# A decoder layer on eight cores: reordering its head and its tail

## The chip, the cores and the metric

One Trainium2 chip, eight cores, two dies of four. Each core computes 16 of the 128 sequences and has its own copy of the weights; nothing passes between cores. The metric is the device time of the slowest core in microseconds.

## What is computed

x and the context are 128 sequences of 64 positions with 128 channels, in float32. The reference, cut to its core:

```python
proj = x @ W_in;  raw, gate = split(proj)                  # 256 channels each
h = silu(causal_conv4(raw, conv_w) + conv_b)
ts, Bmat, C = split(h @ W_x, [64, 80])                     # 64, 16, 16
dt = softplus(ts @ W_dt + b_dt);  A = -exp(A_log)
state = exp(dt * A) * state + dt * Bmat * h                # scan over 64 positions
y = (sum(state * C) + h * D) * silu(gate)
x = layernorm(x + y @ W_out)
x = layernorm(x + attention16(x, ctx, mask, Wq..bv) @ Wo.T + bo)
x = layernorm(x + tanh(x @ w @ aux1 @ aux2 + bias))
```

## The kernel before

The 16 sequences are two half-batches g of eight sequences, 512 columns (sequence, position), with channels or channel-states on the 128 partitions. The program is written per engine (`@block.tensor`, `scalar`, `vector`, `gpsimd`, `sync`), each in its own fixed order; semaphores join them.

**Head.** TensorE transposes x (`xtr`), projects it (`raw0`, `raw1`, `gate0`, `gate1`), and spreads A's logarithm over the partitions (`arep`). ScalarE and VectorE make the convolution out of raw (`last_tap`, `earlier_taps`) and ScalarE's silu gives h. `ssp` is h times W_x; out of it come `dt0` and `dt1` (ScalarE's softplus in three turns, VectorE's `step_sizes`), and B and C. For the first steps, `hrep`, `dtrep` and `brep` spread h, dt and B over partitions with TensorE; for the others DMAs through SBUF and DRAM do (`spread_dt`, `spread_u`, `spread_b`, `spread_c`), in the order in which SP's queue has them.

**Recurrence.** 32 steps s, 16 for each half-batch; a step handles 2 x 128 channel-states. ScalarE computes exp(dt A) into PSUM (`exp_da`), GpSimd dbu = u B (`dbu_of`, u = dt h from `step_inputs`), VectorE the scan (two instructions, c = 0, 1), VectorE or GpSimd the product by C (`times_c`; `POOL_C` lists GpSimd's steps), and TensorE sums the states into y (`add_y`). Everything else is hung between the steps: `pieces(s)` of ScalarE and VectorE, and the table `WORK` for TensorE, whose entries (name, half-batch, PSUM bank) also set the order in which PSUM banks are claimed. The second half-batch's head and the first one's attention run here.

**Tail.** After the last step (`WORK[33]`), the second half-batch goes through output projection (`outp`), first normalisation, q (`qT`), scores (`sc0` to `sc3`), softmax, transposed probabilities (`pt`), values (`pv`), `atr`, `wo`, second normalisation (x2, `x2tr`), `ffn` and third normalisation; the first half-batch joins from `atr` on. Suffixes a and b are halves of the 512 rows. `KEEP_WARM` puts idle products ahead of a job, `BEGUN` starts a later job's sums early. Residuals and biases are TensorE's: `begin_rows` multiplies a row of ones by the bias and the identity by x1 into the bank that W_o's product then adds to:

```python
mm(bank[:, rows_in(part)], ones[:, :], bias..., start=True, stop=False)
if attention:
    rows_of(bank, x1[:, g, :, :], part)
```

Variances go from VectorE (`statistics`) to GpSimd (`deviation`, the power -1/2) and back; ScalarE applies the first half-batch's second and third normalisation, VectorE all others.

## Time and profile before

| | |
|---|---|
| median of 3 runs | 201.5 us (201.09 to 202.17) |
| profiled execution | 202.54 us |
| span of its slowest core, core 0 | 201.0 us (cores: 195.4 to 201.0) |
| busy share, TensorE, VectorE, ScalarE, GpSimd | 75%, 77%, 53%, 64% |
| first scan starts, last scan ends (core 0) | 27.69, 151.29 us |

All rows are of core 0, the slowest. In a timeline row stand the start in us, the duration in us, the engine (PE TensorE, PEld its weight loads, DVE VectorE, ACT ScalarE, POOL GpSimd, SP the queue), the line, the operation, output<-inputs, shapes and the number of instructions in the row, and in brackets how long the engine was idle before and what released it. A float32 product of TensorE has two records. Matmuls are pipelined, so rows overlap slightly.

### The profile page before, as it was taken

To read this page: it belongs to the slowest core of one execution; us is meant where nothing else is said; L and a number is where in the kernel's file an instruction comes from. 1 tells how busy PE (TensorE), PEld (TensorE's weight loads), DVE (VectorE), ACT (ScalarE), POOL (GpSimd) and SP (SyncE) were. 2 spreads that over 40 slices of the span, in tenths; PEclk is the share of its full clock that TensorE was granted. 3 is DMA by queue.
4 is the path that set the end of the run, shared out by engine and by line. 5 is a ranking of instruction groups with operands and counts; after the bars stand their busy time and mean duration, and the time that the engine had idled before them with its cause. 6 is when DMAs were issued, how large, how long until landed. Compare 5 with 4: busy or idle time off the path is not lost.

```text
span 201.0 us, 3307 instructions; the slowest of 8 cores (195.4 to 201.0 us)
## 1 busy us (share of the span) xinstructions
PE 151.1 (75%) x851; PEld 68.0 (34%) x856; DVE 154.8 (77%) x252; ACT 106.0 (53%) x172; POOL 128.3 (64%) x71
## 2 busy tenths in 40 slices
PE   4998799595649458586735997796579989998960
PEld 1742243131112212141702224234152743676530
DVE  5154589996895999998699999999995559844353
ACT  2467455834349973868544567475650046664210
POOL 1089434449999799999769999999961220041111
PEclk9999999969757979969696699999976999999555
DMA  5800289967956028961399300000110000001010
GB/s 103 211 11 0 65 147 207 182 201 126 212 129 163 5 26 214 252 158 23 88 265 206 83 2 0 0 3 14 22 21 0 0 5 0 0 3 43 9 29 26
DMA packets 15587, 16.36 MB, mean 81 GB/s; under 512 B 4809, under 2 KB 9362, under 8 KB 15570
## 3 DMA queue, kind: packets, MB, share of 16 engines
q1 hardware_dynamic: 15288, 16.13, 34.2%
q8 instruction: 8, 0.13, 0.3%
q14 instruction: 9, 0.07, 0.1%
q10 hardware_dynamic: 282, 0.02, 0.1%
HBM read 6.58 MB, written 0.66 MB: 36 GB/s over the span
## 4 chain that ended last, share of the span: by engine, by line
PE 30%; DVE 21%; issue 17%; POOL 14%; ACT 6%; SPq 5%; DMA 5%; DVEq 1%; POOLq 1%; ACTq 0%
POOL dbu L1233 9%; DVE st L990 8%; POOL st L1241 4%; SPq L301 4%; PE ps L448 3%; DVE st L998 3%; PE ps L612 3%; PE ps L570 3%; PE ps L655 3%; DMA b_rep<-bc_rows 3%; PE ps L441 2%; PE ps L601 2%; PE ps L594 2%; DMA x_in<-in_x_dram 2%; ACT ps L705 2%
## 5 line engine op out<-in xcount | busy, mean ns | idle before, releaser
L990 DVE TENSOR_TENSOR_SCAN st<-ps,dbu 128x512 f32<-128x512 f32 x64 | 74.6, 1207 | 6.4 <-ACT ps L705 3.8
L1233 POOL TENSOR_TENSOR dbu<-u_rep,b_rep 128x1024 f32<-128x1024 f32 x30 | 70.3, 2358 | 7.7 <-DMA u_rep<-u 5.9
L705 ACT ACTIVATE ps<-dt_rep,a_rep 128x504 f32<-128x504 f32 x60 | 40.5, 683 | 27.3 <-DVE st L990 26.8
L655 PE MATMUL ps<-st,ysel 128*32 128x512 f32 x128 | 31.0, 756 | 13.9 <-POOL st L1241 7.3
L1241 POOL TENSOR_TENSOR st<-st,c_rep 128x1024 f32<-128x1024 f32 x14 | 32.9, 2352 | 2.9 <-DVE st L990 2.9
L1259 POOL TENSOR_TENSOR rstd<-var_eps,minus_half 128x2 f32<-128x2 f32 (+1 forms) x9 | 7.2, 804 | 29.6 <-DVE var_eps L1015 29.6
L998 DVE TENSOR_TENSOR st<-st,ps 128x1024 f32<-128x1024 f32 x18 | 21.5, 1195 | 0.2 <-DVE st L990 0.2
L655 PEld LDWEIGHTS ps<-st,ysel 128*32 128x32 f32 x128 | 4.5, 118 | 32.4 <-issue 32.2
L693 ACT ACTIVATE prT<-ps 128x512 f32<-128x512 f32 x16 | 9.0, 593 | 10.0 <-PE ps L601 9.1
L601 PE MATMUL ps<-ident,pr 128*128 128x128 f32 x64 | 9.1, 279 | 5.3 <-DVE att L1055 3.8
L776 ACT ACTIVATE pr<-pr 128x1024 f32<-128x1024 f32 x8 | 8.5, 1058 | 5.3 <-DVE pr L1046 5.3
L1046 DVE TENSOR_TENSOR pr<-ps,nmax 128x1024 f32<-128x1024 f32 x8 | 9.8, 1225 | 0.8
L612 PEld LDWEIGHTS ps<-v_bd,prT 128*64 128x64 f32 x256 | 8.9, 148 | 3.8 <-issue 3.7
L601 PEld LDWEIGHTS ps<-ident,pr 128*128 128x128 f32 x64 | 6.8, 140 | 9.9 <-issue 9.8
L1041 DVE TENSOR_REDUCE nmax<-ps 128x16 f32<-128x1024 f32 x8 | 9.7, 1210 | 0.4 <-PE ps L594 0.3
L612 PE MATMUL ps<-v_bd,prT 128*64 128x18 f32 x256 | 9.7, 220 | 0.3 <-ACT prT L693 0.3
L1253 POOL TENSOR_TENSOR f<-x,f 128x512 f32<-128x512 f32 x1 | 1.3, 1267 | 12.5 <-ACT f L790 12.5
L522 PE MATMUL ps<-h,w_x 128*96 128x512 f32 x8 | 6.1, 852 | 4.3 <-DVE h L951 3.4
L714 ACT ACTIVATE ps<-c_rep 128x512 f32<-128x512 f32 x14 | 8.3, 590 | 1.6 <-DVE st L998 1.6
L505 PE MATMUL ps<-xTp,w_conv 128*128 128x512 f32 x16 | 9.1, 722 | 0.0
L594 PE MATMUL ps<-k_bd,qT 64*64 64x512 f32 x64 | 8.7, 614 | 0.4 <-ACT qT L795 0.4
L1217 POOL TENSOR_SCALAR w_conv<-w_conv 128x1024 f32<-128x1024 f32 x1 | 2.8, 2778 | 8.9 <-DMA x<-in_L_attn_conv_b_dram 8.9
(155 smaller groups left out, 240.4 us busy)
## 6 DMA issues: line engine op xcount, KB each, us to landing
dt_rep<-dt SPq DMA_DIRECT2D x16, 256.0 KB, 4.6
u_rep<-u SPq DMA_DIRECT2D x16, 256.0 KB, 5.2
c_rep<-bc_rows SPq DMA_DIRECT2D x8, 256.0 KB, 5.1
b_rep<-bc_rows SPq DMA_DIRECT2D x7, 256.0 KB, 5.0
x_in<-in_x_dram SPq DMA_DIRECT2D x2, 256.0 KB, 4.5
w_conv<-in_L_attn_conv_w_dram SPq DMA_DIRECT2D x1, 512.0 KB
ctx_in<-in_ctx_dram SPq DMA_DIRECT2D x2, 256.0 KB, 4.4
k_bd<-kT SPq DMA_DIRECT2D x32, 16.0 KB
```

The lines of the kernel that those rows point to most:

```text
L505: last = mm(bank, w_conv[:, tap, c * P:(c + 1) * P], xTp[:, g, :, tap:tap + S], start=False, stop=tap == KC - 1)
L594: last = mm(banks[half][b * S:(b + 1) * S, :], qT[heads, (2 * c + b) * S:(2 * c + b + 1) * S], k_bd[heads, 2 * c + b, :, :], start=False, ...
L601: last = nc.tensor.transpose(bank[:, i * P:(i + 1) * P], pr[:, c // 2 % 2, c % 2, i * P:(i + 1) * P], ident[:, :])
L612: last = mm(bank[b * S:(b + 1) * S, pair * 2 * VW:(pair + 1) * 2 * VW], src[:, (pair % 4) * P + b * S:(pair % 4) * P + (b + 1) * S], v_bd[ ...
L655: last = mm(ps[j * C32:(j + 1) * C32, Y_BANK, :], ysel[:, :], st[:, states(s), c * R:(c + 1) * R], start=False, stop=q == NQ - 1, skip_gro ...
L705: A(da[:, c, :].rearrange("p (b s) -> p b s", b=NB)[:, :, 1:], src.rearrange("p (b s) -> p b s", b=NB)[:, :, 1:], ACT.Exp, scale=a_rep[:, ...
L990: V.tensor_tensor_scan(st[:, states(s), c * R:(c + 1) * R], da[:, c, :], dbu[:, s % NDB, c * R:(c + 1) * R], 0.0, ALU.mult, ALU.add).then_ ...
L998: V.tensor_tensor(both, both, ps[:, C_BANK, :].unsqueeze(1).to_broadcast([P, 2, R]), ALU.mult).then_inc(cs_ready, 1)
L1041: V.tensor_reduce(nmax[:, i % 2, :], src, AX.X, ALU.max, negate=True).then_inc(max_ready, 1)
L1046: read_out(V.tensor_tensor(pr[:, i % 2, :, :].rearrange("p c (h s) -> p (c h) s", s=S), src, nmax[:, i % 2, :].unsqueeze(2).to_broadcast([ ...
L1233: Q.tensor_tensor(dbu[:, s % NDB, :].rearrange("p (c r) -> p c r", c=2), u_rep[:, first:first + 2, :], b_rep[:, q, :].unsqueeze(1).to_broa ...
L1241: Q.tensor_tensor(both, both, c_rep[:, q, :].unsqueeze(1).to_broadcast([P, 2, R]), ALU.mult).then_inc(cs_pool, 1)
```

## The change

In the head, TensorE runs eight warm products instead of five, then xtr, vec, one warm product, raw0; `arep` moves behind `ssp`, and `hrep0` behind `brep`. VectorE reduces A after copying ssp, and computes dt between the two h products. SP loads B's third quarter right behind the second. In the recurrence, dt and u of the second channel half come one step earlier (ScalarE's softplus, VectorE, GpSimd); the second half-batch's ssp copy, dt products and softplus come one step later, with the table load ahead of the copy. The last step copies C before its exp and multiplies each half by C behind its own scan. `outp` adds the first channel half as soon as that half of y is gated; for the second half-batch this stands ahead of `pt6`. In the tail, bo and the ffn bias lie in all 128 rows; GpSimd adds bo to x1, VectorE adds x1 to W_o's product (`add_residual`) and, for the first half-batch, the ffn bias; GpSimd applies the second and third normalisation of the first half-batch; the two outputs have their own buffers.

```diff
-HEAD: [("xtr", 0, 7), ("vec", 0, 6), ("arep", 0, 3), ("raw0", 0, 4), ("raw1", 0, 5), ...
-       ("gate1", 0, 3), ("gate0", 1, 0), ("gate1", 1, 1), ("ssp", 0, 6), ("hrep0", 0, 7), ("dt0", 0, 4),
-       ("brep", 0, 5), ("hrep1", 0, 3), ...
+HEAD: [("xtr", 0, 7), ("vec", 0, 6), ("raw0", 0, 4), ("raw1", 0, 5), ...
+       ("gate1", 0, 3), ("gate0", 1, 0), ("gate1", 1, 1), ("ssp", 0, 6), ("arep", 0, 3), ("dt0", 0, 4),
+       ("brep", 0, 5), ("hrep0", 0, 7), ("hrep1", 0, 3), ...
...
-7: [("dt0", 1, 7), ("dt1", 1, 4)],
+8: [("dt0", 1, 7), ("dt1", 1, 4)],
...
-KEEP_WARM = {("raw0", 0): ("raw0", 0, 2), ..., ("pt6", 0): ("pt6", 0, 3), ("pv3", 0): ("pv3", 0, 4), ...
-BEGUN = {("pt6", 1): ("woa", 1), ("pv3", 1): ("wob", 1), ("x2trb", 1): ("ffnb", 1)}
+KEEP_WARM = {("raw0", 0): ("raw0", 0, 1), ..., ("pv3", 0): ("pv3", 0, 4), ("atrb", 1): ("atrb", 1, 2), ...
+BEGUN = {("pt6", 0): ((1, "outpa"), (1, "outpb")), ("atrb", 1): ((1, "ffna"),), ("x2trb", 1): ((1, "ffnb"),)}
...
                 spread_b(0, 1)
+                spread_b(0, 2)
                 for pair in range(2):
                     spread_dt(0, 0, pair)
                     spread_u(0, 0, pair)
                 spread_c(0, 1)
-                spread_b(0, 2)
...
                 if s == 7:
+                    nc.scalar.preload_act_table_set("natural_log_exp_and_others")
+                if s == 8:
                     copy("ssp", 1, ssp[0:SSP, 1, :])
-                    nc.scalar.preload_act_table_set("natural_log_exp_and_others")
...
             early_inputs(0)
-            early_inputs(1)
             step_sizes(0, 0)
             step_inputs(0, 0)
+            early_inputs(1)
...
-            times_c(LAST - 1)
+            for c in range(2):
+                scan(LAST - 1, (c,))
+                dve.wait_ge(c_ready, copies(LAST // 2))
+                dve.wait_ge(scanned, 2 * LAST - 1 + c)
+                half = st[:, states(LAST - 1), c * R:(c + 1) * R]
+                V.tensor_tensor(half, half, ps[:, C_BANK, :], ALU.mult).then_inc(cs_ready, 1)
...
+            def add_residual(g, part=""):
+                dve.wait_ge(x1_biased, g + 1)
+                tiles = tiles_in(part)
+                ins = V.tensor_tensor(x1[:, g, tiles, :], rows("wo" + part, g)[:, tiles, :], x1[:, g, tiles, :], ALU.add)
+                read_out(ins, "wo" + part, g)
+                released(dve, "wo" + part, g)
...
+            def normalise(w, src, dst, done):
+                pool.wait_ge(rstd_ready[w], 1)
+                for i in range(NP):
+                    last = Q.tensor_scalar(dst[:, i, :], src[:, i, :], mv[:, w, i, 0:1], rstd[:, w, i:i + 1],
+                                           ALU.subtract, ALU.mult)
+                last.then_inc(done, 1)
...
+            add_bias(0)
             deviation(0, "a")
             deviation(0, "b")
             deviation(1)
+            normalise(1, x1[:, 0, :, :], x2, x2_ready)
+            add_bias(1)
             add_ffn(0)
             deviation(2)
             deviation(1, "a")
+            normalise(2, f, o[:, 0, :, :], o_ready[""])
             deviation(1, "b")
...
-DVE_WARM, DVE_ONES, DVE_SPREAD, DVE_VEC, DVE_A, DVE_ZERO, DVE_SKIP, DVE_CONSTS = 1, 5, 8, 11, 12, 14, 16, 22
-WARMING = 5
+DVE_WARM, DVE_ONES, DVE_SPREAD, DVE_VEC, DVE_ZERO, DVE_A, DVE_SKIP, DVE_CONSTS = 1, 5, 8, 11, 13, 14, 16, 22
+WARMING = 8
```

In the head, TensorE runs these before (`x` is where A's spreading matrix lies in L485 and the raw convolution vector in L474):

```order
L662 MATMUL ps<-warm 128x512 x5
L425 MATMUL ps<-ident,x_in 128x128 x4
L474 MATMUL ps<-ident,x 128x5 x2
L485 MATMUL ps<-a_log,x 128x32 x4
L463 MATMUL ps<-warm 128x512 x2
L480 MATMUL ps<-xTp,w_in 128x512 x2
```

and these in the changed kernel, with its line numbers:

```order
L668 MATMUL ps<-warm 128x512 x8
L429 MATMUL ps<-ident,x_in 128x128 x4
L483 MATMUL ps<-ident,x 128x5 x2
L469 MATMUL ps<-warm 128x512
L489 MATMUL ps<-xTp,w_in 128x512 x2
L429 MATMUL ps<-ident,x_in 128x128 x4
L520 MATMUL ps<-xTp,w_in 128x512 x4
L531 MATMUL ps<-h,w_x 96x512 x2
L494 MATMUL ps<-a_log,x 128x32 x4
L535 MATMUL ps<-ssp,w_dt 128x512
```

raw (L480, now L489) stands directly behind vec and one warm product; A's products (L485, now L494) stand between ssp and dt.

On GpSimd, at the start of the recurrence (h's early products, then dbu of steps 2 and on, u of the second half, and the first product by C), before:

```order
L1265 TENSOR_TENSOR dbu<-dbu,b_rep 128x512 x2
L1233 TENSOR_TENSOR dbu<-u_rep,b_rep 128x1024 x3
L1249 TENSOR_TENSOR u<-dt,h 128x512
L1233 TENSOR_TENSOR dbu<-u_rep,b_rep 128x1024
L1241 TENSOR_TENSOR st<-st,c_rep 128x1024
```

and changed:

```order
L1289 TENSOR_TENSOR dbu<-dbu,b_rep 128x512 x2
L1242 TENSOR_TENSOR dbu<-u_rep,b_rep 128x1024 x2
L1258 TENSOR_TENSOR u<-dt,h 128x512
L1242 TENSOR_TENSOR dbu<-u_rep,b_rep 128x1024 x2
L1250 TENSOR_TENSOR st<-st,c_rep 128x1024
```

u has moved ahead of dbu of step 4. On TensorE, between the end of the recurrence (the last sums of y, L655) and the first scores of the second half-batch (L594), before:

```order
L655 MATMUL ps<-st,ysel 32x512 x8
L425 MATMUL ps<-ident,att 128x128 x4
L430 MATMUL ps<-x_in,ident 128x256
L570 MATMUL ps<-w_out,yg 128x128 x4
L430 MATMUL ps<-x_in,ident 128x256
L570 MATMUL ps<-w_out,yg 128x128 x4
L441 MATMUL ps<-bias_row,ones 128x512
L430 MATMUL ps<-x,ident 128x512
L448 MATMUL ps<-wT,attT 128x128 x4
L425 MATMUL ps<-ident,x 128x128 x4
```

and changed (sums of y L661, scores L599):

```order
L661 MATMUL ps<-st,ysel 32x512 x8
L451 MATMUL ps<-w_out,yg 128x128 x4
L429 MATMUL ps<-ident,att 128x128 x4
L457 MATMUL ps<-wT,attT 128x128 x4
L429 MATMUL ps<-ident,x 128x128 x4
```

The identity products of x_in and the first channel half of W_out now stand ahead of these rows, before `pt6`; bias and x1 products (L441, L430) are gone.

## Rows read from the trace of the kernel before

**Rows 1.** Windows of core 0: busy us (x instructions) by engine, clock, DMA share, GB/s.

```profile
core 0: us, PE busy (x) PEld busy (x) DVE busy (x) ACT busy (x) POOL busy (x), PEclk, DMA share, GB/s
80.00:125.00 45.00, 32.06 (x185) 13.62 (x186) 41.81 (x51) 28.69 (x48) 42.05 (x20) 0.85 0.49 123
```

**Rows 2.** Timeline of the head: start us, us, engine, line, xrecords [idle before <-releaser].

```profile
1.87 2.29 PE L662 MATMUL ps<-warm 128*128 128x512 bf16 x5 [1.87 <-DVE warm L1117]
...
5.39 1.09 PE L425 MATMUL ps<-ident,x_in 128*128 128x128 f32 x4 [1.23 <-DMA x_in<-in_x_dram]
...
6.58 0.60 ACT L693 ACTIVATE xTp<-ps 128x512 f32<-128x512 f32 x1 [1.17 <-PE ps L425]
...
6.71 1.92 PE L485 MATMUL ps<-a_log,x 128*128 128x32 f32 x8
...
9.27 2.90 PE L480 MATMUL ps<-xTp,w_in 128*128 128x512 f32 x4
...
12.18 4.73 DVE L942 SCALAR_TENSOR_TENSOR prT<-ps,vec,prT 128x488 f32<-128x488 f32 x6 [2.69 <-PE ps L480]
...
12.45 3.60 PE L511 MATMUL ps<-xTp,w_in 128*128 128x512 f32 x8
...
17.77 1.07 PE L522 MATMUL ps<-h,w_x 128*96 128x512 f32 x2 [0.86 <-ACT h L728]
...
18.68 1.02 PE L490 MATMUL ps<-h,x 128*128 128x512 f32 x2
```

**Rows 3.** Timeline of VectorE at the end of the head.

```profile
22.71 1.29 DVE L966 TENSOR_TENSOR dbu<-ps,b_rep 128x512 f32<-128x512 f32 x2 [0.17 <-PE ps L490]
...
23.91 0.68 DVE L957 SCALAR_TENSOR_TENSOR dt<-ps,dt 128x512 f32<-128x512 f32 x1
```

**Rows 4.** Timeline of VectorE and GpSimd around steps 2 to 4.

```profile
40.34 0.80 DVE L1081 MEMSET v_bd<- 64x64 f32 x4
...
41.96 2.36 POOL L1233 TENSOR_TENSOR dbu<-u_rep,b_rep 128x1024 f32<-128x1024 f32 x1 [1.72 <-DMA b_rep<-bc_rows]
...
45.37 1.26 POOL L1249 TENSOR_TENSOR u<-dt,h 128x512 f32<-128x512 f32 x1 [1.05 <-DVE dt L957]
```

**Rows 5.** Timeline of ScalarE, VectorE, GpSimd around steps 7 to 9.

```profile
60.56 1.28 ACT L814 ACT_TABLE_LOAD   x1
...
62.71 2.34 DVE L990 TENSOR_TENSOR_SCAN st<-ps,dbu 128x512 f32<-128x512 f32 x2 [2.75 <-ACT ps L705]
...
68.61 2.36 POOL L1241 TENSOR_TENSOR st<-st,c_rep 128x1024 f32<-128x1024 f32 x1 [1.06 <-DVE st L990]
```

**Rows 6.** Step 18: VectorE (timeline), TensorE (chain of waits, no idle column), GpSimd (timeline).

```profile
96.44 2.32 DVE L990 TENSOR_TENSOR_SCAN st<-ps,dbu 128x512 f32<-128x512 f32 x2
...
96.67 3.66 PE ps L570 x16
...
102.24 1.04 POOL L1259 TENSOR_TENSOR rstd<-var_eps,minus_half 128x4 f32<-128x4 f32 x1 [2.94 <-DVE var_eps L1015]
```

**Rows 7.** Page, costliest groups: the copy of C | busy us, mean ns | idle before.

```profile
L714 ACT ACTIVATE ps<-c_rep 128x512 f32<-128x512 f32 x14 | 8.3, 590 | 1.6 <-DVE st L998 1.6
```

**Rows 8.** Tail: a window as in rows 1, and TensorE's groups by line, 155 to 201 us.

```profile
165.00:185.00 20.00, 19.33 (x220) 12.05 (x217) 13.33 (x32) 12.61 (x23) 2.98 (x3) 1.00 0.00 1
...
L441 PE MATMUL ps<-bias_row,ones 1*128 1x256 f32 (+1 forms) x12 | 6.1, 592 | 0.0
...
L430 PE MATMUL ps<-x,ident 128*128 128x256 f32 (+1 forms) x6 | 2.5, 502 | 0.0
```

**Rows 9.** Timeline of the tail's first normalisation of x2: GpSimd, ScalarE.

```profile
163.15 1.01 POOL L1259 TENSOR_TENSOR rstd<-var_eps,minus_half 128x4 f32<-128x4 f32 x1 [2.83 <-DVE var_eps L1015]
...
164.51 1.50 ACT L763 ACTIVATE x<-ps,rstd 128x128 f32<-128x128 f32 x4 [1.21 <-DVE rstd L1021]
```

**Rows 10.** Timeline of GpSimd and VectorE side by side in the head.

```profile
24.29 1.26 POOL L1265 TENSOR_TENSOR dbu<-dbu,b_rep 128x512 f32<-128x512 f32 x1 [2.85 <-ACT dbu L693]
...
25.12 0.99 DVE L962 TENSOR_TENSOR u<-dt,h 128x512 f32<-128x512 f32 x1 [0.52 <-DVE dt L957]
```

**Rows 11.** Line 1217, GpSimd's only tensor_scalar over a whole tile.

```profile
L1217 POOL TENSOR_SCALAR w_conv<-w_conv x1: 2778/2778/2778, 10.7 to 10.7; 128x1024 f32<-128x1024 f32 x1
```

More of the change, by code:

```diff
@@ L563, in work @@
                 if kind == "outp":
-                    rows_of(bank, x_in[:, g, :, :], part, True)
-                    for c in range(NH2):
-                        released(pe, f"y{c}", g)
-                    for i in PARTS[part]:
-                        for c in range(NH2):
-                            last = mm(bank[:, i * D:(i + 1) * D], yg[:, c, i * P:(i + 1) * P], w_out[:, c, :],
-                                      start=False, stop=c == NH2 - 1, skip_group_check=True)
-                    last.then_inc(work_ready, 1)
+                    if g == 0:
+                        begin_rows(name, g)
+                    released(pe, "y1", g)
+                    projected(bank, g, 1, part).then_inc(work_ready, 1)
                 if kind == "x1tr":
@@ L653, in add_y @@
                     for c in range(2):
+                        if s == LAST - 1 and c == 1:
+                            pe.wait_ge(cs_ready, products(s + 1, False) + 1)
                         j = first % N4 + c
@@ L804, in pieces @@
                 if s == 1:
-                    softplus(0, 1, 0)
-                    softplus(0, 1, 1)
-                if s == 2:
-                    softplus(0, 1, 2)
+                    for turn in range(3):
+                        softplus(0, 1, turn)
                     nc.scalar.preload_act_table_set("exp_and_others")
@@ L978, in early_dbu, with scan @@
                 read_out(last, f"dtrep{2 * s + c}", 0)
-            def scan(s):
+            def scan(s, halves=(0, 1)):
                 if s % 2 == 0 and s >= 2 * NST:
                     added(dve, s // 2 - NST)
-                for c in range(2):
+                for c in halves:
                     dve.wait_ge(exp_ready, s * 2 + c + 1)
@@ L1136, in _ @@
             assert count["consts"] == DVE_VEC
+            earlier_taps(0)
+            earlier_taps(1)
+            read_out(V.tensor_copy(ssp[0:SSP, 0, :], held("ssp", 0)[0:SSP, :]), "ssp", 0)
+            for g, name in ((0, "gate0"), (1, "gate1")):
+                released(dve, name, 1)
+                const(V.memset(da[:, g, :].rearrange("p (b s) -> p b s", b=NB)[:, :, 0:1], 0.0))
+            assert count["consts"] == DVE_ZERO
             settle()
@@ L1157, in _ @@
             early_inputs(0)
-            early_inputs(1)
             step_sizes(0, 0)
             step_inputs(0, 0)
-            for s in range(LAST):
+            early_inputs(1)
+            for s in range(LAST - 1):
                 scan(s)
@@ L1175, in _ @@
             sum_normalised(0, 1, "outp", x1[:, 1, :, :], "b")
-            statistics(1, rows("wo", 0))
-            norm_factors(1, 0)
+            add_residual(0)
+            statistics(1, x1[:, 0, :, :])
             less_maxima(1, 0)
```

196 lines of the change are left out of this document (99 added, 97 removed), and 8 rows, old and new, of the table WORK.

## Prediction

> **What bounds the kernel now.** I read the views from coarse to fine. The windows by engine come first: between 80 and 125 us VectorE is busy 41.81 and GpSimd 42.05 of 45 us, while TensorE has 32.06 [rows 1]. The 32 steps of the recurrence are therefore a chain of GpSimd (the products dbu and a part of the products by C) and VectorE (the scans), and a wait on either of the two is time of the kernel. So I next read the timeline of GpSimd for its idle gaps; between 32 and 145 us there are few, and each has one releaser. In the head (0 to 28 us) no engine is full. There the chain goes through TensorE, the convolution taps of VectorE, the softplus of ScalarE and back, and I read the timeline instruction by instruction. In the tail the windows show TensorE busy 19.33 of the 20 us from 165 to 185, at granted clock 1.00 [rows 8]: that stretch is bound by TensorE.
>
> **The head.** TensorE starts with five warm products in 2.29 us, 0.43 each and the last one's drain [rows 2]. Eight end near 5.45, and x's transposes now start at 5.39, released by x's load; so three more cost at most 0.1 and shift nothing later than this. Between the transposes and raw0 stand today A's eight products (1.92 us from 6.71, when vec's transposes are done) and two warm ones; raw0 starts at 9.27 [rows 2]. After the change one warm product (0.43) follows vec at 6.71, and ScalarE's copy of x, for which raw0 waits, ends at 7.18: raw0 starts near 7.3, 1.95 earlier. The taps of VectorE, which wait for raw0 (12.18 now), move with it. The second half of h then gates ssp (17.77), but TensorE must also have finished the gates, eight records from 12.45 in 3.60 us, 0.43 each, where raw0's and raw1's four took 2.90, mostly 0.85 each [rows 2]. So the engine ran at the lower of its two levels until raw1. raw 7.3 to 10.5, x's second transposes, gates at full level until 15 or a little later, the first half of ssp, the second: I take **-1.7** for ssp, bounds -2.8 (the clock rises before raw0, four records at 0.43) and +3.2 (below, rival four).
> A's products now stand behind ssp, in the place of the first h replicate (1.02 from 18.68 [rows 2]), while VectorE copies ssp. At the higher level they take about half of their 1.92: **+0.1**, bounds 0 and 0.9. Their reduction on VectorE falls into the wait before B's copy; no one needs it until the first exp.
> VectorE multiplies both h replicates by B in 1.29 us, and only then finishes the step sizes dt, at 23.91 [rows 3]. The change takes dt between the two: half of 1.29 is the upper bound, nothing the lower (if softplus were the later one). I take **-0.5**, since the idle ahead of the first product is only 0.17. b_rep of the third quarter is loaded ahead of dt instead of behind both u: SP issues it while it waits for dt anyway, and if dt were there first, dt would wait for that one issue.
>
> **The recurrence.** At the second step GpSimd waits 1.72 us for b_rep and then 1.05 for dt's second half, because the product u of that half stands behind dbu of step 4 [rows 4]. After the change dt's second half follows the memsets on VectorE (they end at 41.14, dt takes 0.68 as in [rows 3]). Then u runs at 41.95 for 1.26, dbu of step 4 for 2.36, and dbu of step 5 starts at 45.57 instead of 46.63: **-1.06**, bounds 0 and -2.77 (both gaps). Queued behind the earlier dt on VectorE is scan 3, 0.7 later; GpSimd does not wait for it there. The early b_rep is what lets dbu of step 4 follow u at once.
> At step 7 ScalarE waits for ssp of the second half-batch, then loads its table (1.28 us), and only then computes the exp that scan 8 needs: VectorE idles 2.75 [rows 5]. The change loads the table first and puts the copy a step later, behind that exp. Of the 2.75, GpSimd feels only the 1.06 that it waits for scan 9 at 68.61 [rows 5]; it is the fuller engine, so **-1.06**, bounds 0 and -2.75. What is late next is dbu, GpSimd's own work. The softplus of the second half-batch goes a step later with it; its dt is used at the same step as before, behind a scan.
> At step 18 GpSimd waits 2.94 us for the first normalisation's variance, which waits for the output projection, 16 records in 3.66 us behind y's second half [rows 6]. Half of them (the first half's channels) can now run before y's second half is gated: -1.83 at most. VectorE's scans of that step end at 98.76, 1.6 before the projection does, and the statistics cannot start sooner: **-1.6**; 0 is the lower bound, for a core whose wait here is short.
>
> **The tail.** Products of a row of ones with the biases take 6.1 us of TensorE in 12 records, of which the two for the last ffn halves stay (four records, some 2.4 us), and products of the identity with x1 take 2.5 [rows 8]. So 3.7 and 2.5, **6.2 us**, leave the engine that bounds this stretch; x's identity products and half of the last projection go into its idle time before y's last half, in the place of three warm products. GpSimd's sum of x1 and the bias (1.26 as u in [rows 4]) runs while TensorE adds up y. The biases are now loaded in 128 rows, with the other constants, long before their first use at step 20; I cost that at nothing. Against that stand three things. The last step copies C on ScalarE (0.59 [rows 7]) ahead of its exp, and its products by C wait for the scan twice: +0.6. The residual is added on VectorE, a 128x512 sum of about 0.68 as dt in [rows 3], in front of the first row maxima, and half of that again in the last block: +0.9. The second normalisation leaves ScalarE, where it took 1.50 from 164.51, for GpSimd, behind its power (163.15, 1.01) [rows 9]. GpSimd needs 1.26 for 512 columns [rows 4], a quarter or a little more for 128, so four take about 1.7. x2 is ready no earlier than now, while TensorE, rid of about 2 us of bias and x1 products ahead of it, would be there a microsecond earlier: +1.0. That leaves **-3.7**, bounds 0 and -6.2.
> VectorE's u, which reads two operands in SBUF, took 0.99 us while GpSimd ran, where dt of the same width with one operand in PSUM took 0.68 [rows 3, 10]. The Trainium skill (SBUF — State Buffer, Who interferes with whom) states that such a VectorE instruction and a GpSimd one that reads SBUF exclude each other, and the later one waits for the end of the other. By that rule the sums and normalisations moved to VectorE and GpSimd would block each other once each, an estimate of 1.7 us more, and the time would be 194.9.
>
> **Sum.** -1.7 +0.1 -0.5 -1.06 -1.06 -1.6 -3.7 = -9.5. The profiled execution took 202.54 us (its slowest core's span is 201.0), so 193.0. The median of the runs, 201.5, lies 1.0 below the profiled one; I do not subtract that again, because the 1.6 of step 18 is owed to this core's long wait. Forecast **193.0 us**.
>
> **Rivals.**
> *One, the recurrence gives nothing back.* VectorE is as full as GpSimd [rows 1]; if it becomes the bound, the 3.7 us of the three gaps turn into waits of GpSimd for scans: 196.7. Against it: its own 2.75 us gap also goes.
> *Two, the tail gives nothing.* TensorE becomes shorter, but x2 on GpSimd, the sums on VectorE and their mutual blocking set the pace: 196.7. For it: VectorE has 13.33 of 20 us there already [rows 8]. Both together: 200.4.
> *Three, slower.* GpSimd's normalisation: a 128x128 tensor_scalar with operands per partition has no row. The only tensor_scalar there took 2.78 us for 1024 columns [rows 11], by width 0.35, at worst the whole 2.78. TensorE executes in order and x2's transposes stand before the third scores, so each further microsecond of the four stops it; the third normalisation sits before the last half's power on the same queue and costs the same again. With d us each the loss beyond my 0.43 is about 8 x (d - 0.43); it turns the gain of 9.5 into a loss from d = 1.6. At 2.78 the time is 193.0 + 18.8 = 211.8.
> *Four, the head gains nothing*, because TensorE stays at its lower level until the gates are done: raw 3.4, transposes 1.05, gates 6.8 and ssp 3.4 from 7.3 end near 22 instead of 18.84, +3.2 instead of -1.7: 197.9. For it: the first eleven microseconds of today are at that level; against it: TensorE now has no gap ahead of the transposes.
>
> **How the numbers follow.** Forecast 0.49, rival one 0.18, two 0.14, both 0.06, three 0.07, four 0.06. The range should leave out no more than both and three: it goes from 190.0 (the head's -2.8 and 2 us more of the tail's bound) to 198.5 (rivals one, two and four with half a microsecond to spare). About 0.5%, 1 us, can be told from no change here. Under 200.5 lie the forecast, one, two, four and half of both: faster 0.90. Half of both lies within: 0.03. Slower is rival three: 0.07.
>
> **What would show it.** raw0 at 7.3 to 7.5 us and the taps near 10.2; first scan near 25.5; no gap of GpSimd for b_rep, and a single one for dt before step 4; VectorE without a gap at scan 8; GpSimd's wait at step 18 under 1.5 us; end of the last scan 5 to 6 us earlier; in the tail four GpSimd normalisations of 0.3 to 0.6 us, TensorE waiting for x2 about 1 us, and the last division 8 to 9 us earlier than now. Wrong is the forecast if the gaps of GpSimd reappear as waits for scans, if a normalisation takes over 1 us, or if raw0 starts after 8 us.

## The result and the profile after

The changed kernel takes 200.51 us (median of 20 runs, 198.46 to 201.98), the kernel before 201.91 (20 runs): ratio 0.9895, 95% interval 0.987 to 0.992. It is faster by 1%, not by the 4.7% that the forecast of 193.0 lies under the 202.54 it starts from, and the time lies outside its range, which ended at 198.5. The profiled execution took 199.4 us; its slowest core is now core 4 with 197.9 us, and core 0, whose rows the prediction used, has 195.8 after 201.0.

The table gives the ends of stages on the timelines, in us. "Scan 12" is the end of the twelfth step's scan, "gate" the start of the last product of y with its gate.

| | x's transposes | first scan | scan 12 | scan 13 | scan 20 | gate | last division | last normalisation ends |
|---|---|---|---|---|---|---|---|---|
| before, core 0 | 5.39 | 27.69 | 75.19 | 79.39 | 104.44 | 154.92 | 185.35 | 198.81 |
| changed, core 0 | 5.33 | 25.22 | 68.75 | 77.88 | 100.56 | 151.19 | 179.80 | 193.58 |
| changed, core 4 | 5.09 | 23.67 | 67.98 | 77.12 | 99.79 | 150.89 | 181.14 | 195.67 |

On core 0 the change is 6.44 us ahead at scan 12, more than the 4.2 that the terms up to there add up to. One step later 1.51 of it is left. So the first thing to read is that step; below, VectorE and then GpSimd of core 4:

```profile
69.01 0.68 DVE L956 SCALAR_TENSOR_TENSOR dt<-ps,dt 128x512 f32<-128x512 f32 x1
69.61 5.16 DVE L1071 COPY pr<-bv 128x128 f32<-128x128 f32 x1
74.69 0.18 DVE L1072 TENSOR_SCALAR maskneg<-maski 128x64 bf16<-128x64 int32 x1
74.80 2.32 DVE L989 TENSOR_TENSOR_SCAN st<-ps,dbu 128x512 f32<-128x512 f32 x2
```

```profile
68.81 2.36 POOL L1242 TENSOR_TENSOR dbu<-u_rep,b_rep 128x1024 f32<-128x1024 f32 x1
71.12 1.27 POOL L1258 TENSOR_TENSOR u<-dt,h 128x512 f32<-128x512 f32 x1
72.35 2.34 POOL L1242 TENSOR_TENSOR dbu<-u_rep,b_rep 128x1024 f32<-128x1024 f32 x1
77.32 2.36 POOL L1250 TENSOR_TENSOR st<-st,c_rep 128x1024 f32<-128x1024 f32 x1 [2.63 <-DVE st L989]
```

The copy of bv over 128 columns, a line that the change does not touch, takes 5.16 us of VectorE. It ends at 74.77, 0.08 after the third of three GpSimd instructions that follow each other without a gap; then GpSimd itself stands still for 2.63, for a scan that stands behind the copy. On seven cores the copy takes 5.15 or 5.16, on core 1 1.62. In the kernel before (VectorE, then GpSimd, core 0) it had run into a hole:

```profile
76.83 0.21 DVE L1066 COPY pr<-bv 128x128 f32<-128x128 f32 x1
```

```profile
74.47 2.36 POOL L1233 TENSOR_TENSOR dbu<-u_rep,b_rep 128x1024 f32<-128x1024 f32 x1
77.17 1.27 POOL L1249 TENSOR_TENSOR u<-dt,h 128x512 f32<-128x512 f32 x1 [0.34 <-DVE dt L957]
```

GpSimd was idle from 76.83 to 77.17, just when the copy came. What closed this hole of 0.34 us is the part of the change that loads the table ahead of ssp's copy and puts the copy, its dt products and softplus a step later: VectorE no longer waits 2.75 for scan 9, so its dt is ready well before GpSimd asks for it (on core 4 dt ends at 69.69, u starts at 71.12). Below, ssp_early takes this part back, and the hole is there again.

The other rows of the changed kernel that answer to those shown before, core 4. The head, TensorE (as [rows 2]):

```profile
6.67 1.96 PE L489 MATMUL ps<-xTp,w_in 128*128 128x512 f32 x4 [0.41 <-ACT xTp L699]
...
9.27 3.60 PE L520 MATMUL ps<-xTp,w_in 128*128 128x512 f32 x8
```

raw0 starts at 6.67 and the four records take 1.96, not 2.90: TensorE is at its higher level during raw already, here and on all eight cores. Steps 2 to 4, VectorE and GpSimd (as [rows 4]):

```profile
35.39 1.51 DVE L1082 CAST identb<-ident 128x128 bf16<-128x128 f32 x1
```

```profile
34.46 2.35 POOL L1242 TENSOR_TENSOR dbu<-u_rep,b_rep 128x1024 f32<-128x1024 f32 x1 [3.47 <-DVE st L989]
38.58 1.26 POOL L1258 TENSOR_TENSOR u<-dt,h 128x512 f32<-128x512 f32 x1 [1.76 <-DVE dt L956]
```

b_rep is no longer waited for, and of the 1.72 and 1.05 before, one gap of 1.76 for dt is left before step 4, as forecast. (The 3.47 ahead of the dbu before it stands where the kernel before waited 2.78 for u_rep.) The cast of the identity is a second case of the copy: it starts while dbu runs and ends at 36.90, 0.09 after it. In the kernel before it had done the same, from a later start (VectorE, core 0; the dbu beside it ended at 40.24):

```profile
39.41 0.92 DVE L1077 CAST identb<-ident 128x128 bf16<-128x128 f32 x1
```

Step 18, GpSimd (as [rows 6]):

```profile
97.59 1.04 POOL L1283 TENSOR_TENSOR rstd<-var_eps,minus_half 128x4 f32<-128x4 f32 x1 [1.68 <-DVE var_eps L1014]
```

The tail: windows by engine (as [rows 8]; core 0, 155 to 185 us, first the kernel before, then the changed one; last core 4 of the changed one, 165 to 170 us), then core 4's GpSimd, TensorE and VectorE around x2 (as [rows 9]):

```profile
155.00:185.00 30.00, 28.59 (x272) 17.87 (x270) 19.07 (x60) 14.83 (x28) 5.38 (x6) 1.00 0.01 1
...
155.00:185.00 30.00, 22.17 (x247) 14.40 (x247) 20.42 (x59) 12.10 (x21) 11.54 (x14) 1.00 0.01 1
...
165.00:170.00 5.00, 5.00 (x30) 2.18 (x24) 2.45 (x2) 2.23 (x4) 0.00 (x0) 0.66 0.02 3
```

```profile
160.49 3.14 POOL L1275 TENSOR_SCALAR x<-x,mv,rstd 128x128 f32<-128x128 f32 x4 [0.18 <-POOL rstd L1283]
...
183.87 3.14 POOL L1275 TENSOR_SCALAR ctx_in<-f,mv,rstd 128x128 f32<-128x128 f32 x4
186.97 0.72 POOL L1283 TENSOR_TENSOR rstd<-var_eps,minus_half 128x2 f32<-128x2 f32 x1
```

```profile
163.77 0.63 PE L429 MATMUL ps<-ident,x 128*128 128x128 f32 x4 [1.90 <-POOL x L1275]
...
164.76 1.61 PE L599 MATMUL ps<-k_bd,qT 64*64 64x512 f32 x8
166.30 1.97 PE L606 MATMUL ps<-ident,pr 128*128 128x128 f32 x8
```

```profile
166.49 1.23 DVE L1046 TENSOR_REDUCE nmax<-ps 128x16 f32<-128x1024 f32 x1 [1.56 <-PE ps L599]
```

TensorE is busy 22.17 of these 30 us, where it had been busy for 28.59 before. What was taken from it has become waiting: the gaps of over 0.3 us behind the end of the recurrence add up to 11.84 us on core 0, against 2.33 before. The longest is the wait for x2, behind GpSimd's four normalisations of 3.14 us. After that wait core 4's TensorE falls to a mean granted clock of 0.66 between 165 and 170 us, so for a part of it to its lower level (eight transposes take 1.97 where core 0's take 1.09), and the core loses 1.64 us against core 0 from the gate to the last division. That is most of why core 4 is the slowest. The other seven cores had the same wait, 1.88 to 1.90, and kept 1.00, so what brings the fall is not shown. Behind the last division the changed kernel is slower than before: 14.57 us to the end in the median of the cores, against 13.46.

In executions of tail_loaded, outp_whole, best1, bits_on_gpsimd, x2_behind_again and best2 some cores ran the whole program at a mean granted clock of 0.74 to 0.79; of these kernels only what undisturbed cores show is used, and of their ratios only best2's.

### The profile page after: what moved, and what is told of

Its sections match the earlier page's. It is cut to its first block, busy times and chain, and to the rows that moved or that the text cites. A ratio compares the mean times of both kernels' runs of the same rounds, so it can differ in the third digit from the quotient of the medians.

```text
span 197.9 us, 3293 instructions; the slowest of 8 cores (193.4 to 197.9 us)
## 1 busy us (share of the span) xinstructions
PE 142.1 (72%) x843; PEld 62.6 (32%) x843; DVE 161.6 (82%) x255; ACT 103.1 (52%) x164; POOL 137.0 (69%) x81
## 4 chain that ended last, share of the span: by engine, by line
DVE 31%; PE 23%; issue 19%; POOL 13%; ACT 8%; DMA 3%; DVEq 1%; POOLq 1%; SPq 1%; ACTq 0%
DVE st L989 12%; POOL dbu L1242 7%; DVE st L997 4%; ACT ps L711 3%; PE ps L606 3%; DMA u_rep<-u 3%; POOL st L1250 3%; DVE pr L1071 3%; PE ps L617 2%; PE ps L535 2%; PE ps L457 2%; PE ps L661 2%; DVE stats L1008 2%; DVE prT L941 2%; PE ps L599 2%
## 5 line engine op out<-in xcount | busy, mean ns | idle before, releaser
L661 PE MATMUL ps<-st,ysel 128*32 128x512 f32 x128 | 30.3, 730 | 15.3 <-DVE st L997 10.0
L997 DVE TENSOR_TENSOR st<-st,ps 128x1024 f32<-128x1024 f32 x17 | 20.3, 1195 | 0.0
L661 PEld LDWEIGHTS ps<-st,ysel 128*32 128x32 f32 x128 | 4.4, 117 | 32.7 <-issue 32.5
L606 PE MATMUL ps<-ident,pr 128*128 128x128 f32 x64 | 10.0, 298 | 3.5 <-DVE att L1060 3.5
L617 PE MATMUL ps<-v_bd,prT 128*64 128x18 f32 x256 | 8.9, 212 | 2.5 <-ACT prT L699 2.3
L429 PE MATMUL ps<-ident,x 128*128 128x128 f32 x16 | 3.6, 339 | 9.4 <-DVE x L1021 7.5
L606 PEld LDWEIGHTS ps<-ident,pr 128*128 128x128 f32 x64 | 7.6, 151 | 7.8 <-issue 7.7
L617 PEld LDWEIGHTS ps<-v_bd,prT 128*64 128x64 f32 x256 | 8.3, 138 | 5.6 <-issue 5.6
L599 PE MATMUL ps<-k_bd,qT 64*64 64x512 f32 x64 | 9.6, 672 | 0.4 <-ACT qT L791 0.4
```

What stands on the lines that cost most here:

```text
L599: last = mm(banks[half][b * S:(b + 1) * S, :], qT[heads, (2 * c + b) * S:(2 * c + b + 1) * S], k_bd[heads, 2 * c + b, :, :], start=False, ...
L606: last = nc.tensor.transpose(bank[:, i * P:(i + 1) * P], pr[:, c // 2 % 2, c % 2, i * P:(i + 1) * P], ident[:, :])
L617: last = mm(bank[b * S:(b + 1) * S, pair * 2 * VW:(pair + 1) * 2 * VW], src[:, (pair % 4) * P + b * S:(pair % 4) * P + (b + 1) * S], v_bd[ ...
L661: last = mm(ps[j * C32:(j + 1) * C32, Y_BANK, :], ysel[:, :], st[:, states(s), c * R:(c + 1) * R], start=False, stop=q == NQ - 1, skip_gro ...
L997: V.tensor_tensor(both, both, ps[:, C_BANK, :].unsqueeze(1).to_broadcast([P, 2, R]), ALU.mult).then_inc(cs_ready, 1)
```

## The experiments

**First: is it the copy, and what does it wait for?** The theory "blocked copy" (VectorE stands still inside the copy until GpSimd pauses) against a recurrence with full engines, and against slow memory.

copy_on_scalar:

```diff
+                    A(bv_cols, bv[:, 0:1].to_broadcast([P, P]), ACT.Copy).then_inc(bv_ready, 1)
-                V.tensor_copy(bv_cols, bv[:, 0:1].to_broadcast([P, P])).then_inc(bv_ready, 1)
```

> The changed kernel, with the copy of bv into 128 columns (5.15 us on VectorE on seven cores, 1.62 on core 1; 0.21 before) made by ScalarE instead. Theory, blocked copy: VectorE waits inside that copy until GpSimd pauses, and nothing else hides there. VectorE loses the 5 us, scans 13 to 32 end 4.5 to 5 us earlier than in the changed kernel, and the time falls by about that: 195.5 to 196.5, 0.97 of the kernel before. Rival, full engines: the recurrence is bound by VectorE and GpSimd anyway, the 5 us come back as waits for GpSimd's dbu and the time stays near 200. Rival, crowded memory: whatever reads SBUF at that moment is slow; then ScalarE's copy takes some microseconds too, and the exp behind it comes late.

199.61 us, ratio 0.9903 (0.9877 to 0.9929): 0.9 us under the changed kernel, not the 4 to 5 expected. By the time alone the full engines had it, until VectorE's timeline was read (core 0; ScalarE's copy first):

```profile
67.82 0.29 ACT L822 ACTIVATE pr<-bv 128x128 f32<-128x128 f32 x1
```

```profile
71.03 5.10 DVE L1072 TENSOR_SCALAR maskneg<-maski 128x64 bf16<-128x64 int32 x1
```

ScalarE's copy needs 0.29 us, so the memory is not slow. The next instruction on VectorE, the mask from SBUF to SBUF, 0.18 us before, has inherited the whole wait, 5.09 to 5.13 on all eight cores. The wait belongs to the place, not to the copy.

copy_ahead_of_dt:

```diff
-                    step_sizes(1, 1)
                     attention_constants()
+                    step_sizes(1, 1)
```

> The changed kernel, with the same copy still on VectorE, but put ahead of the second step-size sum dt, for whose product u GpSimd has to wait. Theory, blocked copy: GpSimd now runs dry behind the one dbu that is under way, so the copy ends within 0.1 us of that dbu's end and takes 2.0 to 2.4 us instead of 5.15; GpSimd gets a gap of about 0.8 us before u. The time falls by 2 to 3 us against the changed kernel, to 197.5 to 198.5. Rival, crowded memory: the copy still takes about 5 us, since the same transfers run, and the time does not fall.

197.27 us, ratio 0.979 (0.9751 to 0.9829), 3.2 us under the changed kernel, where 2 to 3 were expected. VectorE, then GpSimd, core 0:

```profile
68.96 2.22 DVE L1071 COPY pr<-bv 128x128 f32<-128x128 f32 x1
71.11 0.18 DVE L1072 TENSOR_SCALAR maskneg<-maski 128x64 bf16<-128x64 int32 x1
```

```profile
68.75 2.35 POOL L1242 TENSOR_TENSOR dbu<-u_rep,b_rep 128x1024 f32<-128x1024 f32 x1
72.15 1.26 POOL L1258 TENSOR_TENSOR u<-dt,h 128x512 f32<-128x512 f32 x1 [1.05 <-DVE dt L956]
```

The copy ends 0.08 behind the one dbu, as expected, 2.20 to 2.23 us on all cores, and the mask slips through GpSimd's gap in 0.18.

before_copy_later (the copy behind scan 14 in the kernel before):

```diff
+                if s == 13:
+                    V.tensor_copy(bv_cols, bv[:, 0:1].to_broadcast([P, P])).then_inc(bv_ready, 1)
```

> The kernel before, with only this copy put two steps later, behind scan 14 (end 82.70 us), where GpSimd had no gap from 78.40 on. Theory, blocked copy: it takes 4 to 7 us there instead of 0.21, until GpSimd runs out of scans or dbu buffers; it ends within 0.1 us of the end of a GpSimd instruction; the time rises by 3 to 6 us, to 205 to 208. Rival, something else in the change makes the copy slow (transfers, a moved step): 0.2 us as before, and the time is unchanged, 201.5 to 202.

202.65 us, ratio 1.0049 (1.0026 to 1.0072). The expectation of 4 to 7 us missed: the copy took 0.62 or 0.63, and the time rose by 0.5%, not by 3 to 6 us. VectorE, then GpSimd, core 0:

```profile
82.57 0.63 DVE L1101 COPY pr<-bv 128x128 f32<-128x128 f32 x1
```

```profile
80.76 2.35 POOL L1242 TENSOR_TENSOR st<-st,c_rep 128x1024 f32<-128x1024 f32 x1
83.07 4.68 POOL L1234 TENSOR_TENSOR dbu<-u_rep,b_rep 128x1024 f32<-128x1024 f32 x2
```

It was held, three times its 0.21, and again until 0.09 behind the end of a GpSimd instruction, but it got in between two that follow each other closely. Core 1 of the changed kernel shows the same (1.62, then the mask 1.27), and so does core 4 of norms_on_scalar (the mask, 1.56). So a wait can end at each boundary between GpSimd instructions, or last across two of them. What decides between the two was not found.

no_sbuf_copies (the mask on GpSimd as well):

```diff
-                const(V.tensor_scalar(maskneg[:, :], maski[:, :], 0, NEG, ALU.is_equal, ALU.mult))
+                    Q.tensor_scalar(maskneg[:, :], maski[:, :], 0, NEG, ALU.is_equal, ALU.mult).then_inc(mask_ready, 1)
```

> The changed kernel without either of the two small VectorE instructions from SBUF to SBUF at step 11: bv's copy on ScalarE, the mask (an integer comparison, 128x64) on GpSimd itself, behind its second u. In copy_on_scalar the mask took over the wait of the copy (5.1 us where the changed kernel had 0.18). Theory, blocked copy: now nothing is left to be blocked, scan 13 ends 3.4 us behind scan 12 instead of 9.1, and the time is 195.0 to 196.0, 5 us under the changed kernel (200.5). Rival, full engines: the wait turns up at the next step or as GpSimd's wait for scans, and the time stays above 198.

196.17 us, ratio 0.9724 (0.9687 to 0.9761). Scan 13 ends 3.96 behind scan 12 instead of 9.13, and GpSimd does the mask in 0.45. The run that differs by the blocked instruction alone is copy_on_scalar: 199.61 to 196.17, 3.4 us, and 3.3 of it lie between first and last scan (medians of the cores, 124.31 and 120.99). So the wait of 5.1 us costs 3.4; the rest is won back later. The 4.3 between the changed kernel's 200.5 and 196.2 also hold a head that was 1.05 faster in this profile (18.91 against 19.96), which the edit does not touch. The rival of full engines, under which the whole wait would have come back, falls.

**Second: what the parts of the change are worth,** each undone on no_sbuf_copies.

u_late:

```diff
-                if s == 2:
+                if s == 3:
                     step_sizes(0, 1)
...
-                if s == 2:
+                if s == 3:
                     step_inputs(0, 1)
```

> As no_sbuf_copies, with dt and u of the second channel half back at step 3 (VectorE and GpSimd), one part of the change undone. Theory of the prediction: GpSimd's gap in front of u is back, 1.06 us more than no_sbuf_copies. Rival, VectorE is the bound of steps 2 to 12: GpSimd's gap costs nothing, within 0.3 us at scan 12.

198.41 us, ratio 0.9832 (0.9784 to 0.9881). At scan 12 the cores are 1.3 us later behind the first scan. GpSimd's gap before u grows from 1.76 to 2.82, by exactly the 1.06 of the prediction, and VectorE waits 1.58 for dbu behind it (both core 2, GpSimd first):

```profile
41.67 1.26 POOL L1258 TENSOR_TENSOR u<-dt,h 128x512 f32<-128x512 f32 x1 [2.82 <-DVE dt L959]
```

```profile
45.35 2.34 DVE L992 TENSOR_TENSOR_SCAN st<-ps,dbu 128x512 f32<-128x512 f32 x2 [1.58 <-POOL dbu L1242]
```

The last scans end 1.4 us later behind the first ones (median of the cores 122.38 against 121.00). The time rose by 2.2; the slowest core of the profiled execution also had a late head (22.33 us to the first scan), which the edit does not touch.

ssp_early (ScalarE's copy of ssp back ahead of its table load, at step 7, with its dt products and softplus a step earlier):

```diff
                 if s == 7:
+                    copy("ssp", 1, ssp[0:SSP, 1, :])
                     nc.scalar.preload_act_table_set("natural_log_exp_and_others")
-                if s == 8:
-                    copy("ssp", 1, ssp[0:SSP, 1, :])
...
```

> As no_sbuf_copies, with the second half-batch's ssp copy back at step 7 ahead of the table load, and its dt products and softplus a step earlier, one part of the change undone. Theory, VectorE is the bound there: its gap of 2.75 us ahead of scan 9 is back in full, 2.5 to 2.8 us more than no_sbuf_copies at scan 12. The prediction's own figure was 1.06, what GpSimd feels. Rival: no effect, under 0.3 us, because VectorE waits for dbu later anyway.

197.25 us, ratio 0.9777 (0.9727 to 0.9826). VectorE's gap is back in full, and so is GpSimd's hole in front of the second u (core 0, VectorE first; the hole is 0.34 or 0.35 on all cores):

```profile
58.14 2.34 DVE L987 TENSOR_TENSOR_SCAN st<-ps,dbu 128x512 f32<-128x512 f32 x2 [2.75 <-ACT ps L713]
```

```profile
72.60 1.28 POOL L1253 TENSOR_TENSOR u<-dt,h 128x512 f32<-128x512 f32 x1 [0.34 <-DVE dt L954]
```

Scan 9 ends 5.09 behind scan 8 instead of 2.35. Scan 12 ends 2.8 later and the last scan 1.7 (medians of the cores, from the first scan): VectorE is the bound here, and gets part of it back later. The time rose by 1.1, with overlapping intervals. So the part that wins 2.8 us at scan 12 is the one that closes the hole which the copy had used.

outp_whole (both channel halves of the projection behind y's second half):

```diff
-                    if g == 0:
-                        begin_rows(name, g)
                     released(pe, "y1", g)
+                    if g == 0:
+                        begin_rows(name, g)
```

> As no_sbuf_copies, with the first half-batch's output projection whole again behind y's second half, one part of the change undone. Theory of the prediction: 1.6 us more, on the cores where GpSimd's wait for the variance at step 18 was long; there the wait grows from 0.9 to about 2.7. Rival, VectorE is the bound: its gap ahead of the statistics (0.98) grows by what the projection comes later, up to 1.8, on every core, and the time by 1.5 to 1.8. Second rival: both engines have work to spare by then and catch up, under 0.4.

199.32 us, which is not read (see above). On core 1, VectorE ahead of the statistics waits 3.26, in no_sbuf_copies 0.96; from scan 13 to scan 20 it needs 2.3 us more there, 2.0 on core 0, and 2.5 and 1.8 of that are left at the last scan. VectorE of outp_whole, core 1:

```profile
95.21 0.89 DVE L1011 BATCH_NORM_STATS2 stats<-ps 128x6 f32<-128x128 f32 x4 [3.26 <-PE ps L452]
```

head_undone (the old order of TensorE and VectorE in the head, five warm products):

```diff
-        HEAD: [("xtr", 0, 7), ("vec", 0, 6), ("raw0", 0, 4), ("raw1", 0, 5), ...
+        HEAD: [("xtr", 0, 7), ("vec", 0, 6), ("arep", 0, 3), ("raw0", 0, 4), ("raw1", 0, 5), ...
...
-WARMING = 8
+WARMING = 5
```

> As no_sbuf_copies, with the head's order of before: A's eight products ahead of raw0 with two warm products, five warm products at the start, VectorE's reduction of A ahead of the taps, the first h product ahead of dt; dt between the h products and B's third quarter early are kept. Theory of the prediction: raw0 starts 1.95 us later and the first scan 1.6 later; time 1.6 more. Theory from the spans of the cores: TensorE also reaches the higher clock later in the old order, so the first scan starts 22.3 us behind x's arrival on most cores instead of 18.6 to 20.7, and the time rises by 2 to 3 us. Rival: the gain of the head is swallowed by the first waits for u_rep; under 0.5 us at scan 6.

198.9 us, ratio 0.9859 (0.9829 to 0.9888), 1.35% more than no_sbuf_copies, 2.7 us. From x's transposes to the first scan the cores need 21.70 in the median, in no_sbuf_copies 18.91, in the kernel before 22.30.

warming_five (the new order, five warm products; on x2_behind_scores below):

```diff
-WARMING = 8
+WARMING = 5
```

> As x2_behind_scores, with five warm products at the start instead of eight. They end near 4.2 us, x's transposes start near 5.2, so TensorE has a gap of about a microsecond there again. Theory, the head's gain is the order alone: raw0 still starts 1.7 us behind x's transposes and the first scan stays 18.6 to 20.7 us behind them; the time is within 0.5 us of x2_behind_again. Rival, the clock: TensorE reaches its higher level later, the records of raw and the gates take 0.85 instead of 0.43 for longer, and the first scan comes 1.5 to 3 us later on most cores; the time rises by as much.

197.21 us, ratio 0.9736 (0.9681 to 0.979), and 20.2 us to the first scan against 18.95. So of the head's 2.8 the order gives 1.5 and the three warm products at most 1.25. That second figure is loose: the median of the same eight-product head lies between 18.7 and 20.05 in the other profiles, and bits_on_gpsimd and best2, which differ by the three products alone, have 19.96 and 19.99. TensorE, core 1 of warming_five, shows by what means they act: four records of raw in 3.21 (3.75 on six other cores, 1.96 on one), where eight warm products mostly leave 1.96.

```profile
4.87 1.09 PE L430 MATMUL ps<-ident,x_in 128*128 128x128 f32 x4 [0.70 <-DMA x_in<-in_x_dram]
...
6.90 3.21 PE L490 MATMUL ps<-xTp,w_in 128*128 128x512 f32 x4
```

**Third: why the tail gave so little.**

norms_on_scalar (on copy_on_scalar: both normalisations of the first half-batch back on ScalarE, with VectorE's `norm_factors`):

```diff
-            normalise(1, x1[:, 0, :, :], x2, x2_ready)
...
-            normalise(2, f, o[:, 0, :, :], o_ready[""])
```

> As copy_on_scalar, and the two normalisations of the first half-batch that GpSimd took over (3.14 us each for four blocks) go back to ScalarE, with their factor -mean/deviation made by VectorE, as in the kernel before. Theory, GpSimd's normalisation sets the tail's pace: TensorE's wait of 1.9 us for x2 falls to about 0.7, the power of the last half (0.7 us late behind the third normalisation) comes at once, and the time is 1.0 to 2.0 us under copy_on_scalar. Rival, TensorE was no longer the bound of the tail: the wait moves to the scores and the row maxima, and the time is within 0.5 us of copy_on_scalar.

199.09 us, ratio 0.9868 (0.9837 to 0.9898), 0.5 less than copy_on_scalar: the rival's figure. TensorE's wait for x2 fell to 1.58 on four cores and to 0.80 on four.

x2_behind_scores (on no_sbuf_copies):

```diff
-("x2tr", 0, 7), ("sc2", 1, 4),
+("sc2", 1, 4), ("x2tr", 0, 7),
```

> As no_sbuf_copies, and in the tail TensorE's transposes of x2 stand behind the third scores instead of ahead of them. Theory, order of the tail: TensorE no longer stands still 1.9 us for GpSimd's normalisation, VectorE's third row maxima lose their 1.56 us gap, and no core drops to the lower clock between 165 and 170 us (one to three cores did, 1.65 us each): 1.5 to 3 us under no_sbuf_copies. Rival: the tail is set by the chain through softmax (VectorE, ScalarE, TensorE in turn) and the 1.9 us only moves to the next wait: less than 0.5 us.

195.31 us, ratio 0.9678 (0.9635 to 0.9722), against 196.17. From the last scan to the last division the median is 29.31 instead of 30.34; VectorE runs from the second to the third row maxima without a gap, and TensorE's wait is down to 0.90 (core 0):

```profile
158.48 0.59 PE L592 MATMUL ps<-maskneg,identb 128*128 128x512 bf16 x2 [0.90 <-DVE pr L1054]
159.00 1.09 PE L601 MATMUL ps<-k_bd,qT 64*64 64x512 f32 x8
160.02 0.66 PE L430 MATMUL ps<-ident,x 128*128 128x128 f32 x4
```

The order cost 1.0 us by this, 0.9 in the time, with overlapping intervals; the expected 1.5 to 3 was too much.

tail_loaded (on x2_behind_scores: nine more idle products in the tail):

```diff
+("pv2", 1): ("pv2", 1, 2), ("pv3", 1): ("pv3", 1, 2), ("woa", 1): ("woa", 1, 1),
+("wob", 1): ("wob", 1, 1), ("x2tra", 1): ("x2tra", 1, 2), ("ffna", 1): ("x2trb", 1, 1)
```

> As x2_behind_scores, with nine more idle products (0.43 us each at the higher clock, 3.9 us together) on TensorE in the tail: two each ahead of the third and fourth values and of the first x2 transposes of the last half-batch, one each ahead of both last W_o products and the first ffn product. Prediction's reading, TensorE bounds the tail: 3 to 4 us more, back to 198.5 to 199.5. Theory from the trace, TensorE waits 10 to 12 us in the tail since the change and the chain goes through softmax and the normalisations: at most 0.7 more, and up to 1 less where the products hold the higher clock behind 180 us.

The two parts of the tail take 29.30 and 13.91 us in the median, in x2_behind_scores 29.31 and 14.21: 3.9 us of work more on TensorE cost nothing there, so TensorE no longer bounds the tail. (The run's 197.45 us is not read, see above.)

**Fourth: towards a better version.** best1 and bits_on_gpsimd take VectorE's cast of the identity and four memsets (0.80) to GpSimd's idle time ahead of step 2; best1 also splits GpSimd's third normalisation; x2_behind_again repeats a kernel; best2 is bits_on_gpsimd with five warm products.

```diff
-            def attention_bits():
-                const(V.tensor_copy(identb[:, :], ident[:, :]))
...
+            Q.tensor_copy(identb[:, :], ident[:, :]).then_inc(mask_ready, 1)
```

> As x2_behind_scores, with VectorE's cast of the identity (0.8 to 1.0 us, stretched from 0.22 by GpSimd) and the four memsets of v_bd (0.80) moved to GpSimd's idle time ahead of step 2, and GpSimd's third normalisation split in two halves around the last half's power. Theory, VectorE is the bound of the recurrence and each microsecond taken from it counts: 1.5 to 1.8 us by scan 6, 0.5 in the last block; 193 to 194. Rival: steps 2 to 4 wait for u_rep's DMAs, so VectorE's microseconds there are free; 0 to 0.5.

> As x2_behind_scores, with VectorE's cast of the identity and its four memsets of v_bd on GpSimd, ahead of step 2. Theory, VectorE is the bound of the recurrence from step 3 on: scan 6 ends 1.7 to 1.9 us earlier behind scan 1, all of it is kept to scan 32, and the time is 1.3 to 1.9 us under x2_behind_again. Rival: later waits (scan 8 on for ScalarE or dbu) take it back; under 0.5 us at scan 32.

> The same kernel as x2_behind_scores, for the comparison on one chip: 195 to 196, ratio to the kernel before 0.965 to 0.972.

> As bits_on_gpsimd, with five warm products at the start instead of eight. Theory, the eight products bring the low clock: no core under 0.8 mean granted clock in any run, and the time is 1 to 2 us under warming_five (197.2, ratio 0.9736): 195 to 196. Rival, the low clock comes with VectorE's and GpSimd's fuller recurrence or by chance: two or more cores under 0.8 again, time 198 to 200.

On core 3 of best1 (clock 0.898) scan 6 ends 17.74 us behind scan 1, on core 0 of x2_behind_scores 19.72, and scan 32 116.24 against 117.97: VectorE's time there counts in full, and 1.7 of the 2.0 is kept. best1's split brought nothing to be seen. In time best1 with 199.5 us, x2_behind_again with 201.2 and best2 with 197.1 (medians) missed their expectations; bits_on_gpsimd's 199.35 lies 1.85 under x2_behind_again as expected, but both had cores under a mean granted clock of 0.8. x2_behind_again is the kernel that had taken 195.31, so its 5.9 us more are not the program's. best2 has the ratio 0.9628 (0.9553 to 0.9702), the lowest of all; its interval overlaps that of x2_behind_scores, and both beat the changed kernel. Which of the two is better is open. Its expectation of no core under 0.8 failed, so the low clock does not hang on the three warm products alone; what brings it stays open.

## Why the prediction was wrong

By its terms, with core 0 of both kernels:

- **Head: -2.1 forecast, -2.4 on core 0** (from x's transposes to the first scan), -1.6 to -3.7 on the others and -3.4 in the median of no_sbuf_copies. raw0 at 6.67 to 7.24 is the forecast; the missed part is that three more warm products bring the higher level before raw, a case that stood in the bound of -2.8. Rival four was wrong.
- **u and dt, ssp and table load: -2.12 forecast, -3.97 between the first scan and scan 12.** Right in kind, too small in size at this point. The step that was mis-sized is "Of the 2.75, GpSimd feels only the 1.06": the term went by GpSimd because that engine looked fuller, and ssp_early shows VectorE's whole gap, 2.8, at scan 12. u_late shows 1.3 for the other term, and the two add up to 4.1. Of ssp's 2.8, 1.7 are left at the last scan and 1.1 in the time: that the time comes near the 1.06 is luck.
- **The blocked copy: 0 forecast, +4.93** (lead 6.44 at scan 12, 1.51 at scan 13). This is the step that failed: the change was costed by the instructions it moves, and closing the engines' gaps was booked as pure gain. The ssp term itself closed GpSimd's gap of 0.34 at 76.83, and that gap had a user, VectorE's copy. At the end the wait costs 3.4 us (copy_on_scalar against no_sbuf_copies). Half of the warning stood in the trace of the kernel before: the copy in 0.21 inside that hole, and the cast of the identity, of the same size, in 0.92 beside dbu. That the cast needs only 0.22 alone was seen on core 2 of the changed kernel, after the result.
- **Step 18: -1.6 forecast, 2.0 to 2.3 when it is undone in outp_whole.** The changed kernel is also 2.4 faster than before between scans 13 and 20 on core 0, but that is no measure of it: no_sbuf_copies, with the same projection and no blocked copy, needs 25.03 there, the kernel before 25.05. In the changed kernel GpSimd had run ahead during the copy, and VectorE then goes through without a wait.
- **The recurrence as a whole:** the forecast added its three gaps up to 3.7 and let them stand to the end. Even without the blocked copy the lead behind the first scan falls from 3.9 at scan 13 to 2.6 at the last scan on core 0, and to 1.0 in the median of the cores. That is the mechanism of rival one, in part.
- **Tail: -4.3 behind the gate forecast (with the last step's +0.6, -3.7), -1.5 measured;** the last step itself cost nothing (3.88 ahead at scan 20, 3.73 at the gate). "This stretch is bound by TensorE" was true of the kernel before only. Once the products were gone, TensorE was no longer the bound, as tail_loaded shows; the chain of scores, row maxima, exp and transposes that took its place is read from the timelines. GpSimd needs 0.785 us per normalisation, not 0.43. By rival three's formula that costs 2.8 us, just what the tail missed; but norms_on_scalar, which takes the normalisations from GpSimd, gained only 0.5, so this agreement is chance. Rival two was right that the tail gives less, but neither x2 on GpSimd (0.5) nor the mutual blocking (0.17, below) is the larger part.

In sum, core 0 ended 5.2 us earlier. Without the blocked copy (no_sbuf_copies) core 0 ends at 191.7, 9.3 earlier, near the 9.5 of the forecast, but by luck: there the head gave 3.7 instead of 2.1, the recurrence 2.6 instead of 3.7 and what follows it 3.0 instead of 3.7. The time is the slowest core's, and the forecast followed the core that was the slowest before: no_sbuf_copies takes 196.17 us, and the slowest core of its profile, core 5, 194.0. In the changed kernel's profile the clock drop after the wait for x2 took 1.64 more of the slowest core.

The Trainium skill (SBUF — State Buffer, Who interferes with whom) names copies, casts and tensor_scalar instructions of VectorE, where their operands meet its conditions, among those that can shut GpSimd out or be shut out by it. The prediction had weighed this very section, but for sums with two SBUF operands in the tail, where it put 1.7 us (193.0 and 1.7 are 194.7, not its 194.9); what is seen there is 0.17 (a normalisation beside GpSimd of 0.77 instead of 0.60). The traces agree with the part that was not applied: 5.16, 5.10 and 2.22 us, each ending within 0.1 us behind a GpSimd instruction. They go further where the later one should get in at the end of the other: the 5.16 and 5.10 us ran on across two such ends. The sums with one operand in PSUM kept their 0.68 beside dbu.

## What to carry to other kernels

Before an idle gap is closed, look for what uses it: list the short instructions of the other engine that fall into it, and see how long their like takes where the partner is busy. One that is stretched elsewhere (0.92 against 0.22 us) can be stretched here too: in these runs by 0.4 to 4.9 us, at most for as long as the partner had work queued up. Add up the gains behind a common start, stage by stage, since a lead at one step need not last to the end. Work removed from a full engine counts only up to the next chain; idle products put back are a cheap test of where that is.
